# The first reading of a graph matrix by rows and columns in turn, with the diagonal tile parked

### What does this kernel compute?

```python
d = 1 / sqrt(adj.sum(-1))
z = leaky_relu((d[:, None] * (adj @ (d[:, None] * x))) @ W1 + b1, 0.1)
d2 = maximum(sq[:, None] + sq[None, :] - 2 * z @ z.T, 0)       # sq = (z * z).sum(-1)
S  = exp(-sqrt(d2 + 1e-10) / 2), kept for the 4 largest of each row, 0 elsewhere
A2 = S + adj
out = layernorm(x + (lap_mul(A2, x) @ W2 + b2))                # lap_mul as in the line of z
```

### What does the change do?

The order of the first reading becomes: all of row 0; then for k = 0 to 6 the tiles of row k+1 right of the diagonal and the diagonal tile (k+1, k+1), and all tiles of column k below the diagonal. The products follow the columns. A product with gg > 0 no longer continues an open accumulation: the sum so far is copied back from `conv1_t` by a product with the identity, and every product's result is copied to `conv1_t` by ScalarE. The diagonal tile waits in a place of its own (`park`, 2 halves) until its column is through. Row sums are kept for all 8 rows at once (`acc`), which takes three folds per tile; the ring has 4 half slots instead of 7. The last product, (7, 7), is done behind the second half of the high tiles, and the high rows are taken in the order 7, 5, 6, 4, 3, 2, 1, 0. The load of x is issued behind the first two tiles.

```diff
-    SLOTS = 7
+    SLOTS = 4
-    def columns(ii):
-        return [*range(ii + 1, SUPERS), *range(ii + 1)]
+    def first_reading():
+        tiles = [(0, gg) for gg in range(1, SUPERS)] + [(0, 0)]
+        for k in range(SUPERS - 1):
+            down_k = [(ii, k) for ii in range(k + 1, SUPERS)]
+            along = [(k + 1, gg) for gg in range(k + 2, SUPERS)] + [(k + 1, k + 1)]
+            tiles += along + down_k if k < SUPERS - 2 else down_k + along
+        return tiles
+    PRODUCT = [(0, 0)]
+    for k in range(SUPERS - 1):
+        PRODUCT += [(ii, k) for ii in range(k + 1, SUPERS)] + [(k + 1, k + 1)]
+    def parked(n):
+        return TILE[n][0] == TILE[n][1] < SUPERS - 1
 ...
+            def tile_used(n, h):
+                free = [(s_summed, n + 1)]
+                if TILE[n] in PRODUCT_NO:
+                    free.append((s_prod_half, low_done(PRODUCT_NO[TILE[n]], h)))
+                return free
             for n in range(TILES1):
+                if n == 2:
+                    sp.dma_start(y1[:, :], x_in).then_inc(s_x, 16)
 ...
+                    if parked(n):
+                        if ii > 0:
+                            free = tile_used(TILE_NO[ii - 1, ii - 1], h)
+                    elif RING_NO[n] >= SLOTS // 2:
+                        free = tile_used(ring_tiles[RING_NO[n] - SLOTS // 2], h)
+                    load_half(n, ii, gg, h, tile_half(n, h), free)
 ...
-                nc.vector.tensor_tensor(col_acc[:, :], col_acc[:, :], ring_slot(n, h), ALU.add).then_inc(s_summed, 1)
+                nc.vector.tensor_tensor(half_sum[:, :], tile_half(n, 0), tile_half(n, 1), ALU.add).then_inc(s_summed, 1)
+                dve.wait_ge(s_summed, n + 1)
+                nc.vector.tensor_tensor(half_sum[:, :2 * SB], half_sum[:, :2 * SB], half_sum[:, 2 * SB:],
                                         ALU.add).then_inc(s_fold, 1)
 ...
+                    nc.vector.tensor_tensor(acc[ii][:, :], acc[ii][:, :], half_sum[:, :SB], ALU.add
+                                            ).then_inc(s_acc_half, 1)
 ...
+                    nc.vector.tensor_tensor(acc[ii][:, :], acc[ii][:, :], half_sum[:, SB:2 * SB], ALU.add
+                                            ).then_inc(s_acc, 1)
 ...
+            def low_half(p, h):
+                ii, gg = PRODUCT[p]
+                n = TILE_NO[ii, gg]
+                if h == 0:
+                    if p > 1:
+                        pe.wait_ge(s_low, p - 1)
+                    pe.wait_ge(s_y1, gg + 1)
+                    if gg > 0:
+                        pe.wait_ge(s_low, PRODUCT_NO[ii, gg - 1] + 1)
+                        for c in range(SB // BANK):
+                            at_ps = p % 2 * SB + c * BANK
+                            nc.tensor.matmul(prod_ps[:, at_ps:at_ps + BANK], ident[:, :],
+                                             conv1_t[:, ii * SB + c * BANK:ii * SB + (c + 1) * BANK],
+                                             start=True, stop=False)
 ...
+            row_sums(0)
+            for p in range(LOW - 1):
+                low_half(p, 0)
+                for k in range(1, SUPERS - 1):
+                    if PRODUCT[p] == AFTER[k]:
+                        row_sums(k)
+                low_half(p, 1)
+            row_sums(SUPERS - 1)
```

More of the change, by code:

```diff
@@ L48, in resnorm_graph_kernel, with down, right_of, low_done @@
     TILE_LATE = TILE_OF - BEHIND
-    def columns(ii):
-        return [*range(ii + 1, SUPERS), *range(ii + 1)]
-    def tile_number(ii, gg):
-        return ii * SUPERS + columns(ii).index(gg)
+    def first_reading():
[5 more added lines that the diff above has]
+        return tiles
+    TILE = first_reading()
+    TILE_NO = {tile: n for n, tile in enumerate(TILE)}
+    FIRST_OF = [min(TILE_NO[ii, gg] for gg in range(SUPERS)) for ii in range(SUPERS)]
+    LAST_OF = [max(TILE_NO[ii, gg] for gg in range(SUPERS)) for ii in range(SUPERS)]
+    AFTER = [TILE[n + 1] if n + 1 < TILES1 else None for n in LAST_OF]
+    PRODUCT = [(0, 0)]
+    for k in range(SUPERS - 1):
+        PRODUCT += [(ii, k) for ii in range(k + 1, SUPERS)] + [(k + 1, k + 1)]
+    PRODUCT_NO = {tile: p for p, tile in enumerate(PRODUCT)}
+    def parked(n):
+        return TILE[n][0] == TILE[n][1] < SUPERS - 1
+    RING_NO, ring_tiles = {}, []
+    for n in range(TILES1):
+        if not parked(n):
+            RING_NO[n] = len(ring_tiles)
+            ring_tiles.append(n)
+    def down(k):
+        return k and SUPERS - 1 - k if k > 2 else (SUPERS - 1, SUPERS - 3, SUPERS - 2)[k]
+    def right_of(k):
+        return SUPERS - 1 - down(k)
     def row_start(k):
-        return k * (k - 1)
+        return sum(2 * right_of(i) for i in range(k))
     def high_tiles():
-        return [(k, j) for k in range(1, SUPERS) for j in range(k)]
-    def down(k):
-        return SUPERS - 1 - k
+        return [(k, j) for k in range(1, SUPERS) for j in range(right_of(k))]
+    LAYER_AT = [max(row_start(k + 1) + 1, 5 + 2 * k) for k in range(SUPERS - 1)]
+    LOWER_ORDER = [SUPERS - 2, SUPERS - 1, *range(SUPERS - 3, 0, -1)]
+    def low_done(p, h):
+        return 2 * p + h + 1 + (2 if p == LOW - 1 else 0)
+    def high_done(v):
+        return 2 * LOW + v + 1 - (2 if v < 2 else 0)
     d_row = nc.dram_tensor("d_row", (BLOCKS, P), fp32).ap()
@@ L78, in resnorm_graph_kernel @@
         WORD, ROWS = 4, N * 4
-        sb("arena", [P, 6 * N + 4 * HALF * F])
+        sb("arena", [P, 6 * N + 3 * SB])
         def at(name, offset, shape, dt=fp32):
@@ L86, in resnorm_graph_kernel @@
         conv1_t = at("conv1_t", B, [P, N])
-        ring = at("ring", C + 4 * SB * WORD, [P, SLOTS * HCOLS])
+        ring = at("ring", C + (4 * SB + HCOLS) * WORD, [P, SLOTS * HCOLS])
+        park = at("park", C + (4 * SB + 5 * HCOLS) * WORD, [P, 2 * HCOLS])
+        acc_at = [6 * ROWS + 2 * SB * WORD, *(C + (4 + i) * SB * WORD for i in range(4)),
+                  6 * ROWS, 6 * ROWS + SB * WORD, 6 * ROWS + 2 * SB * WORD]
+        acc = [at(f"acc{ii}", acc_at[ii], [P, SB]) for ii in range(SUPERS)]
+        y1_h = [at(f"y1_h{gg}", acc_at[gg], [P, SB], fp32r) for gg in range(SUPERS)]
         whole_ring = at("whole_ring", C + (4 * SB + 2 * HCOLS) * WORD, [P, 3 * HCOLS])
@@ L120, in resnorm_graph_kernel, with tile_half @@
         y_stage = at("y_stage", 6 * ROWS + SB * WORD, [P, 2, HALF * F])
-        def ring_slot(tile, h, start=0, size=HCOLS):
-            return ring[:, ds((tile * 2 + h) % SLOTS * HCOLS + start, size)]
+        def tile_half(n, h, start=0, size=HCOLS):
+            if parked(n):
+                return park[:, h * HCOLS + start:h * HCOLS + start + size]
+            at_slot = (RING_NO[n] * 2 + h) % SLOTS * HCOLS + start
+            return ring[:, at_slot:at_slot + size]
         def whole_slot(v, start=0, size=HCOLS):
-            return whole_ring[:, v % 3 * HCOLS + start:v % 3 * HCOLS + start + size]
+            return whole_ring[:, (v + 1) % 3 * HCOLS + start:(v + 1) % 3 * HCOLS + start + size]
         def upper_slot(v, start=0, size=HCOLS):
@@ L151, in resnorm_graph_kernel @@
         sq = sb("sq", [P, BLOCKS])
-        top = sb("top", [P, BLOCKS, 8])
-        top_at = sb("top_at", [P, BLOCKS, 8], u32)
+        top = at("top", 6 * ROWS + 2 * SB * WORD, [P, BLOCKS, 8])
+        top_at = at("top_at", 6 * ROWS + 2 * SB * WORD + BLOCKS * 8 * WORD, [P, BLOCKS, 8], u32)
         best = sim = top[:, :, 0:K]
@@ L180, in resnorm_graph_kernel @@
         s_summed = sem("tile_halves_summed")
-        s_fold = sem("column_sums_folded")
-        s_colsum = sem("column_sums_ready")
+        s_fold = sem("tile_sums_folded")
+        s_acc_half = sem("row_sums_half_added")
+        s_acc = sem("row_sums_added")
         s_sums = sem("row_sums_in_psum")
         s_sums_c = sem("row_sums_copied")
+        s_low = sem("low_products_kept")
+        s_row_added = sem("high_rows_added")
         s_root = sem("roots_ready")
@@ L251, in load_half @@
                              ).then_inc(s_tile[h], 16)
[L253 to L256, removed]
+            def tile_used(n, h):
[3 more added lines that the diff above has]
+                return free
             for n in range(TILES1):
-                ii = n // SUPERS
+                if n == 2:
+                    sp.dma_start(y1[:, :], x_in).then_inc(s_x, 16)
+                ii, gg = TILE[n]
                 for h in range(2):
[L261 to L265, removed]
+                    free = []
+                    if parked(n):
+                        if ii > 0:
[3 more added lines that the diff above has]
+                    load_half(n, ii, gg, h, tile_half(n, h), free)
             for k, j in high_tiles():
@@ L269, in _ @@
                     v = row_start(k) + j * 2 + h
-                    free = [(s_prod_half, v + (2 * LOW - 2))]
-                    if v < 3:
-                        free = [(s_prod_half, v + (2 * LOW - SLOTS + 1)), (s_summed, v + (2 * TILES1 - SLOTS + 1))]
+                    free = [(s_prod_half, high_done(v - 3))] if v >= 3 else \
```

(187 more changed lines are left out.)

34 lines of the change are left out of this document (7 added, 27 removed).

### What did one profiled run look like?

One profiled execution on the slowest core, in us unless ns is written; L12 is line 12 of the kernel. 1 busy time (PEld: TensorE's weight loads), 2 busy tenths in 40 slices (PEclk: granted clock), 3 DMA queues, 4 the chain that ended last, 5 costly groups with the idle time before them and its releaser, 6 DMA issues.

```text
span 2900.0 us, 24329 instructions
## 1 busy us (share of the span) xinstructions
PE 2568.4 (89%) x9604; PEld 1601.7 (55%) x9604; DVE 2220.6 (77%) x780; ACT 1014.5 (35%) x1144; POOL 818.6 (28%) x710
## 2 busy tenths in 40 slices
PE   0246689999999997778999999999999989999998
PEld 0122334444578875555777777777777734444443
DVE  5888888776578885999999999999999932454334
ACT  0000000000366664445676767676667600000000
POOL 0000000000000000002555555555555507765500
PEclk9877889999999998999999999999999999999999
DMA  9999999888589992002334343434343399999984
GB/s 404 398 391 405 414 389 396 335 325 308 214 315 355 364 363 78 0 1 87 112 119 123 120 130 111 131 118 129 114 126 119 106 355 372 356 354 333 342 330 149
DMA packets 95488, 702.73 MB, mean 242 GB/s; under 512 B 12716, under 2 KB 26076, under 8 KB 61980
## 3 DMA queue, kind: packets, MB, share of 16 engines
q1 hardware_dynamic: 85884, 680.13, 62.4%
q0 software_dynamic: 9504, 21.22, 2.3%
HBM read 692.83 MB, written 8.47 MB: 242 GB/s over the span
## 4 chain that ended last, share of the span: by engine, by line
PE 59%; ACT 2%; DMA 2%; DVE 1%; SPq 0%; issue 0%; POOL 0%; DVEq 0%
PE score_ps L1006 26%; PE prod_ps L891 17%; PE prod_ps L1034 10%; PE score_ps L999 3%; PE prod_ps L959 2%; ACT scores_even L563 1%; ACT scores_odd L563 1%; DMA late_ring<-adj_tiles 1%; PE score_ps L1072 1%; PE score_ps L1063 0%; DMA whole_ring<-adj_tiles 0%; DMA y_rows<-x_y 0%; SPq L371 0%; PE score_ps L950 0%; PE score_ps L941 0%
## 5 line engine op out<-in xcount | busy, mean ns | idle before, releaser
L423 POOL TENSOR_TENSOR lower_quarters<-quarters,upper_piece 128x512 fp32r<-128x512 f32 x416 | 530.4, 1297 | 416.6 <-ACT upper_piece L537 416.6
L891 PE MATMUL prod_ps<-ring,y 128*128 128x512 f32 x1152 | 518.2, 613 | 113.8 <-DMA ring<-adj_tiles 91.2
L620 DVE TENSOR_TENSOR col_acc<-col_acc,ring 128x4096 f32<-128x4096 f32 x112 | 495.6, 4425 | 119.4 <-DMA ring<-adj_tiles 118.3
L891 PEld LDWEIGHTS prod_ps<-ring,y 128*128 128x128 f32 x1152 | 226.1, 198 | 399.2 <-issue 375.7
L891 PE MATMUL prod_ps<-late_ring,y_late 128*128 128x512 f32 x1024 | 443.7, 594 | 3.1 <-DMA late_ring<-adj_tiles 3.1
L1006 PE MATMUL score_ps<-z_h 128*128 128x512 f32 x1024 | 347.8, 421 | 0.0
L563 ACT COPY scores_even<-score_ps 128x1024 f32<-128x1024 f32 x256 | 259.8, 1015 | 220.0 <-PE score_ps L1006 219.9
L563 ACT COPY scores_odd<-score_ps 128x1024 f32<-128x1024 f32 x256 | 259.8, 1015 | 210.7 <-PE score_ps L1006 210.7
L891 PEld LDWEIGHTS prod_ps<-late_ring,y_late 128*128 128x128 f32 x1024 | 194.3, 191 | 242.4 <-issue 240.3
L1006 PE MATMUL score_ps<-z_l,z_h 128*128 128x512 f32 x1024 | 321.8, 396 | 0.0
L1006 PE MATMUL score_ps<-z_h,z_l 128*128 128x512 f32 x1024 | 316.3, 390 | 0.0
(11 more groups left out here) (112 smaller groups left out, 2239.4 us busy)
## 6 DMA issues: line engine op xcount, KB each, us to landing
ring<-adj_tiles SPq DMA_DIRECT2D x128, 2048.0 KB, 9.7
late_ring<-adj_tiles SPq DMA_DIRECT2D x76, 2048.0 KB, 9.2
whole_ring<-adj_tiles SPq DMA_DIRECT2D x56, 2048.0 KB, 8.4
quarters<-adj_tiles SPq DMA_DIRECT2D x208, 512.0 KB, 4.0
x_y<-x_part SPq DMA_DIRECT2D x12, 512.0 KB, 3.9
y<-x_part SPq DMA_DIRECT2D x1, 4096.0 KB, 13.3
work<-d_row POOLq DMA_DIRECT2D x8, 512.0 KB, 8.4
y_rows<-x_y SPq DMA_DIRECT2D x8, 512.0 KB, 5.4
```

What stands on the lines that cost most here:

```text
L423: nc.gpsimd.tensor_tensor(lower_quarters[:, b, at_c], quarters[:, b, at_c], upper_pieces[i % UP][:, :].bitcast(fp32), ALU.subtract).then_i ...
L620: nc.vector.tensor_tensor(col_acc[:, :], col_acc[:, :], ring_slot(n, h), ALU.add).then_inc(s_summed, 1)
L891: last = nc.tensor.matmul(prod_ps[:, ds((m % 2) * SB + c * BANK, BANK)], stationary(b), moving(b * SB + c * BANK), start=start and b == 0, ...
```

### How long did it take before?

| | before |
|---|---|
| time, median of 3 | 2907.23 us |
| profiled execution, its time / its span | 2901.78 / 2900.0 us |
| TensorE busy | 2568.4 us (89%) |
| VectorE busy | 2220.6 us (77%) |
| ScalarE busy | 1014.5 us (35%) |
| moved by DMA | 702.73 MB, mean 242 GB/s |
| last fp32 product of the first reading starts | 767.5 us |
| last half tile of the first reading is issued | 717.8 us |
| load of x (4 MB), issued first, to landing | 13.3 us |
| TensorE busy from 868 to 1068 us (high tiles) | 198.17 of 200 us |

### What was expected?

DMA-bound early and TensorE-bound later, the stretches add up with a two-tile ring: 178 + 419 + 193 + 20 + 16 us gives 826 against 768; less perhaps 5, about 50 us more, 2957 us, range 2905 to 2995.

### What happened to the run time?

Change in run time: +2.5%.

The changed kernel takes 2981.15 us (median of 4 runs, 2980.47 to 2982.41), the kernel before 2907.98 us beside it: a ratio of 1.0251, 95% interval 1.0238 to 1.0263, or 73 us more. The profiled execution has a span of 2978.6 us against 2900.0.

The account below looks back on a forecast made before the run.

Parts of the forecast that it names:

- the reading and the products would take turns instead of overlapping: First reading, ring of two tiles: DMA goes at TensorE's pace in columns, TensorE waits in rows; the stretches add up.
- the identity products, which bring a partial sum back to PSUM, would show in full in the columns: Column products with gg > 0: two identity matmuls add 1.7 us each, 15.4 us a product; 28 column products take 419 us.
- the last product of the first reading would end at 826 us: End of the low products: the last one was put at 826 us against 768 in the kernel before.
- the sum had 178: Start of the first column: row 0, row 1, x and the first column tile take 17 x 10.5 = 178 us.
- the gaps between two columns: Between columns: 21 row and diagonal tiles take 220 us, less some 4.5 us six times for halves loaded ahead, 193.
- a burst after a pause starts slowly: TensorE's first product after a pause: 16.07 us against 13.7, counted seven times, 16 us.
- summing a tile: VectorE in the first reading: 9.2 us a tile, below the 10.5 us load, so it shouldn't bound.
- High tiles, search and second product keep their work; starting the high tiles without waiting for row 7 gives back perhaps 5 us: Everything after the low products: work unchanged, and an earlier start of the high tiles saves perhaps 5 us.

### Why was the prediction right on the sign and short on the size?

It had forecast 2957 us, 50 more; the kernel took 2981 us, 73 more. The main cause is the one it named: with room for two tiles, the reading and the products take turns. So the loads that aren't hidden and the work that the new order adds both show in the time. Taken away, the identity products gave 39 us, the ring of two tiles with the parked tile (for one of three tiles with nothing parked) 29 us, and the late product of tile (7, 7) 8 us (9.5 by the traces). Of the 29, what the ring and what the parked tile cost was not taken apart.

- That the reading and the products would take turns instead of overlapping: right. A column tile's place comes free only when it has been multiplied, and the ring holds two tiles, so the DMA falls to 293 GB/s in the second column, and then TensorE stands still for 25.8 us while the DMA fetches the next row at 424 GB/s. In two kernels of this order that park nothing (they multiply the diagonal tile at once, with the scaled x of the column before in place of its own), a third tile in the ring took the time from 3003.4 to 2952.5 us, 51 us less.
- That the identity products, which bring a partial sum back to PSUM, would show in full in the columns (1.7 us each, 21 times, 36 us): right, and the largest single cost, although TensorE waits 136 us for tiles in the same stage. Without them (the partial sums left out) the kernel took 2942.1 us, 39 us less, for 48 us of work removed. They stand in the stretches in which TensorE sets the pace, its idle time in others.
- That the last product of the first reading would end at 826 us: counted alike, with product (7, 7) in its old place, the trace has 822 us. In part that is luck. The first column began at 168.9 us where the sum had 178. A tile came in 9.8 us at 428 GB/s, not in 10.5, and of the gaps between two columns the first three were some 5 us shorter than counted (52.3 us for the first, where its terms give 58.5), but the fifth was 12 us longer (28.3 against 16.5).
- That a burst after a pause starts slowly: right. A product took 16.89 us after a pause of 34.9 us in which the granted clock averaged 0.56 (near the lower of the two levels, 1.2 GHz), and 13.90 us once at 2.4 GHz. The Trainium skill, "TensorE: Matmul & The Clock Gate", section "HAM oscillation — how this bites in real kernels", describes a clock lost at each wait for the DMA between bursts; this trace agrees, with some 2 to 3 us lost a pause.
- That summing a tile (9.2 us, in four steps for most tiles) would stay below the load of one: right, but closely. VectorE waited for tiles in 58 places, 185 us in all; in the pause from 286 to 321 us it was busy for 32.6 of 35 us.
- The step that failed is "High tiles, search and second product keep their work; starting the high tiles without waiting for row 7 gives back perhaps 5 us". The high tiles are the 28 that are read a second time. Search and second product did keep their time (1767 us from the start of the search in both), but the high tiles took 24 us more. The longer ring before had let the first high half tile be asked for 43 us ahead of its product. Now it is asked for 75 us later, at 799.7 us, when tile (7, 6) frees its place, and 11 us ahead; the second follows at 806.6 us, and the third waits for product (7, 7), which was put behind the second. Some 17 us are lost between 806 and 853 us: 14.5 us of idle time in three waits, the rest at a granted clock of 0.82. Another 2 us are the last row's sums and the transposes of d, which stood ahead of this stage before, and some 5 us lie in the rest of it. With product (7, 7) put back ahead of the high tiles the kernel took 2972.9 us, 8 us less. With three tiles in the ring, nothing parked and no identities besides, the high tiles took 343.0 us against 342.6 in the kernel before.
- Together: with three tiles in the ring and nothing parked, no identities and product (7, 7) in front, the same order took 2904.3 us, level with the 2907.2 us of the kernel before (ratio 0.9989, 0.9979 to 1.0). So these costs are as large as the whole loss. It is not the lost room alone: with its ring held to 6 half slots, the amount that the change has with its parked tile, the old order took 2941.4 us, 40 us less than the change. Held to 4 half slots the old order took 3087.0 us, 106 us more than the change, which has the parked tile's 2 besides, and 84 us more than the new order with nothing parked and the same 4. The order by columns bears a short ring better; but the sums of eight rows and the parked tile take the room that made the old order run.

### What carries over to other kernels?

An order that offers work sooner is worth only as much of it as the buffer between the loader and the consumer can hold. Where loads that need slow work and loads that need none come in long runs, count for each run which engine sets the pace, and how many tiles can be loaded ahead at its end: the fewer they are, the more of the two rates adds up (here a third tile took one tile's load, 9.9 us, off a pause of 31.3 us). In such a run the engine that sets the pace shows most of any work added to it, 39 of 48 us here, although it idled for over 100 us in the same stage. And look at what the freed or lost room did beyond the stage: the last tiles' places are those in which the next stage's first loads land.

### What did the runs show that had not been expected?

- The old order's time goes steeply with its ring: 2907 us with 7 half slots, 2941 with 6, 3087 with 4. With 4 a second wait has grown beside that for tiles: the diagonal product's for its own row's d, 68.6 us against 21.7 with 6.
- The identities and product (7, 7), taken away together from the kernel with the longer ring, gave 48 us, the sum of the 39 and 8 that they gave one by one. That they add up because they lie in different stretches of the same chain is read from the timelines, not tested.
- At equal room the new order is not the worse one: with 4 half slots and nothing parked 3003 us against 3087, with 6 half slots 2953 against 2941, and 2904 with the partial sums left out and product (7, 7) ahead of the high tiles. What it needs beside the ring, a place to park and the partial sums brought back, costs more than it gains.
